# A Mamba-style scan over 16 states: one DVE scan for each pair of states, with one product for each pair

**Trace summary.** How to read it: one execution, slowest core, us unless ns; L and a number is a source line. 1 busy time by engine, 2 the same in 40 slices (tenths; PEclk the granted TensorE clock), 3 DMA queues, 4 the chain that set the end, 5 groups by cost and what they waited for, 6 DMA issues and landing times. The chain is left out here.

```text
span 745.2 us, 8900 instructions; the slowest of 8 cores (731.7 to 745.2 us)
## 1 busy us (share of the span) xinstructions
PE 617.4 (83%) x2206; PEld 321.3 (43%) x2206; DVE 644.4 (86%) x1439; ACT 429.3 (58%) x934; POOL 431.7 (58%) x200
## 2 busy tenths in 40 slices
PE   4999989998427779688798898888888689997897
PEld 3634444588203334333354344344343345453543
DVE  6999986589327999999999999999999999997632
ACT  2831024666336677678678778678678678761110
POOL 1160002354317978878879878878878878871100
PEclk9999999999756896898879999999999889999899
DMA  8212331257969006000000002200002200006301
GB/s 266 76 56 86 85 85 60 82 192 189 173 107 191 32 16 211 32 3 27 31 1 30 32 0 87 88 2 29 32 3 98 101 0 30 0 1 199 101 29 42
DMA packets 31299, 54.18 MB, mean 73 GB/s; under 512 B 5456, under 2 KB 19280, under 8 KB 30864
## 3 DMA queue, kind: packets, MB, share of 16 engines
q1 hardware_dynamic: 30528, 51.05, 24.3%
q10 hardware_dynamic: 720, 2.58, 1.1%
HBM read 51.70 MB, written 1.92 MB: 72 GB/s over the span
## 5 line engine op out<-in xcount | busy, mean ns | idle before, releaser
L895 POOL TENSOR_TENSOR drive<-du,raw_bc 128x1280 f32<-128x1280 f32 (+1 forms) x129 | 340.6, 2655 | 64.2 <-DVE state L928 34.7
L928 DVE TENSOR_TENSOR_SCAN state<-full_decay,s,drive 128x320 f32<-128x320 f32 x256 | 225.0, 879 | 0.0
L830 ACT ACTIVATE warm_decay<-span,a_par 128x320 f32<-128x320 f32 x256 | 135.7, 530 | 119.1 <-DVE s4T L921 112.4
L1030 PE MATMUL y_ps<-prod,ident 128*128 128x320 f32 x256 | 108.4, 512 | 43.6 <-DVE prod L934 43.4
L921 DVE SCALAR_TENSOR_TENSOR s4T<-warm_decay,drive 128x320 f32<-128x320 f32 x256 | 120.5, 471 | 16.3 <-POOL drive L895 9.2
L832 ACT ACTIVATE full_decay<-span,a_par 128x320 f32<-128x320 f32 x256 | 131.3, 513 | 0.0
L608 PE MATMUL u_ps<-xnT,w_place 128*128 128x512 f32 (+1 forms) x304 | 113.9, 535 | 1.8 <-ACT raw_bc L275 1.8
L419 POOL TENSOR_TENSOR u_all<-u_all,w_place 128x378 f32<-128x378 f32 (+1 forms) x32 | 35.8, 1138 | 109.1 <-ACT w_place L328 109.1
L983 PE MATMUL dt_ps<-xnT,w_g_sb 128*128 128x320 f32 x256 | 92.4, 443 | 0.0
L1030 PEld LDWEIGHTS y_ps<-prod,ident 128*128 128x128 f32 x256 | 44.4, 204 | 110.6 <-DVE prod L934 95.1
L608 PEld LDWEIGHTS u_ps<-xnT,w_place 128*128 128x128 f32 x304 | 54.4, 198 | 58.1 <-issue 54.6
(11 more groups left out here) (217 smaller groups left out, 766.5 us busy)
## 6 DMA issues: line engine op xcount, KB each, us to landing
w_place<-in_w_u SPq DMA_DIRECT2D x32, 512.0 KB, 3.4
w_g_sb<-in_w_g SPq DMA_DIRECT2D x16, 512.0 KB, 3.4
w_place<-in_w_out SPq DMA_DIRECT2D x4, 1280.0 KB, 6.8
w_place<-in_w_out SPq DMA_DIRECT2D x3, 1024.0 KB, 5.7
w_place<-in_rows ACTq DMA_DIRECT2D x4, 512.0 KB, 6.3
w_a_sb<-in_w_a SPq DMA_DIRECT2D x1, 2048.0 KB, 11.4
w_b_sb<-in_w_b SPq DMA_DIRECT2D x1, 2048.0 KB, 17.1
raw_bc<-bc_scr SPq DMA_DIRECT2D x4, 372.0 KB, 8.8
```

Source lines behind the costliest of these rows:

```text
L830: act.activation(warm_decay, span[:, c % 2, rest], ACT.Exp, scale=a_par[:, k:k + 1]).then_inc(wexp_ok, 1)
L895: pool.tensor_tensor(drive[:, k % RING_U:k % RING_U + many], du[:, c % 2].unsqueeze(1).broadcast_to([P, many, TOK]), b_bc[:, n:n + many], ...
L928: dve.tensor_tensor_scan(state[k % 2], full_decay[k % 2], drive[:, k % RING_U, WARM:], s0[:, k % N:k % N + 1], ALU.mult, ALU.add).then_inc ...
L1030: pe.matmul(y_ps, ident[:], prod[k % RING_C], start=False, stop=(n == N - 1)).then_inc(sum_ok, 1)
```

**Starting point.**

- device time, median of 3 (lowest to highest): 754.65 us (749.42 to 755.8)
- profiled execution: own time / span of its slowest core: 746.94 us / 745.2 us
- spans of the 8 cores: 731.7 to 745.2 us
- busy over the span: PE, DVE, ACT, POOL: 617.4, 644.4, 429.3, 431.7 us
- busy from 250 to 640 us (390 us): PE, DVE, ACT, POOL: 328.21, 387.60, 292.59, 324.82 us
- granted TensorE clock from 250 to 640 us: 0.93 of full speed
- TensorE's wait for products (`y_ps` L1030 <- DVE `prod` L934), 300 to 600 us: 31.3 us in 42 waits

**Task.**

```python
delta = softplus(dt @ Wdt.T + dt_bias)          # D = 2048 channels
def step(state, xs):                            # N = 16 states for each channel
    dA = jnp.exp(d_t[..., None] * A)
    state = dA * state + (d_t * u_t)[..., None] * B_t[:, None, :]
    y_t = jnp.einsum('bdn,bn->bd', state, C_t)
y = (y + u * D_param) * silu(gate); out = y @ W_out.T
```

**Patch.** Two states lie side by side as 642 columns: each state's 320 columns behind one more. In that extra column the step size is 1e30, so its Exp with a negative A is zero, and the drive there is `s0`; the scan therefore starts anew at it. The scan runs in place over its decays, in a PSUM tile of two banks, of which there are two. One product takes both states, and TensorE still does one sum a state, but signals once a pair. `drive` has three pair slots in a new order of columns, and the products two. The warm sums write over their own decays, in two buffers (one in PSUM, one in SBUF). `finish` comes directly after the first scan of the next chunk, ahead of the warm sums. `spans` follows the scan of states 10 and 11.

```diff
-        RING_U, RING_C = 6, 4
+        RING_U, RING_C, PAIR = 3, 2, 2
...
+        PARTED = PAIR * (1 + FULL)
+        drive = sb("drive", [P, RING_U, 2, PARTED])
...
+        warm_decay = [ps("warm_decay", [P, 512])[:, 0:WARM], s4_room[:, 0:WARM]]
+        pair_bank = [ps(f"pair{x}", [P, PAIR * 512]) for x in range(2)]
+        states = [bank[:, 0:PARTED] for bank in pair_bank]
+        by_state = lambda p: states[p % 2].rearrange("p (n t) -> p n t", n=PAIR)
...
+            def factors(p):
+                c = p // PAIRS
                 act.wait_ge(r_ok, c + 1)
+                for x in range(PAIR):
+                    k = PAIR * p + x
+                    need(act, warm_ok, k - 1)
+                    act.activation(warm_decay[x], span[:, c % 2, rest], ACT.Exp, scale=a_par[:, k:k + 1]).then_inc(wexp_ok, 1)
+                need(act, prod_ok, p - 1)
+                for x in range(PAIR):
+                    k = PAIR * p + x
+                    act.activation(by_state(p)[:, x], span[:, c % 2, parted_step], ACT.Exp, scale=a_par[:, k:k + 1]).then_inc(fexp_ok, 1)
...
-                    need(pool, scan_ok, k + many - RING_U)
-                    pool.tensor_tensor(drive[:, k % RING_U:k % RING_U + many], du[:, c % 2].unsqueeze(1).broadcast_to([P, many, TOK]),
-                                       b_bc[:, n:n + many], ALU.mult).then_inc(drive_ok, many)
+                    p, x = divmod(k, PAIR)
+                    need(pool, scan_ok, p + 1 - RING_U)
+                    to = drive_of(p)[:, :, x:x + many, 1:]
+                    steps_u = two(du[:, c % 2]).unsqueeze(2).broadcast_to([P, 2, many, WARM])
+                    rows = b_bc[:, n:n + many].rearrange("p n (x t) -> p x n t", x=2)
+                    pool.tensor_tensor(to, steps_u, rows, ALU.mult).then_inc(drive_ok, many)
                     if n == SPANS_AT + 2 and c + 1 < DC:
                         steps_times_u(c + 1)
...
+                decay = warm_decay[k % PAIR]
+                dve.scalar_tensor_tensor(out=decay, in0=decay, scalar=1.0, in1=warm_drive(k),
+                                         op0=ALU.mult, op1=ALU.mult, accum_out=s0(k)).then_inc(warm_ok, 1)
+
+            def scan(p):
+                dve.wait_ge(warm_ok, PAIR * (p + 1))
+                dve.wait_ge(fexp_ok, PAIR * (p + 1))
+                dve.tensor_tensor_scan(states[p % 2], states[p % 2], drive[:, p % RING_U, 1], 0.0, ALU.mult, ALU.add).then_inc(scan_ok, 1)
+
+            def product(p):
+                n = PAIR * (p % PAIRS)
+                dve.wait_ge(scan_ok, p + 1)
+                need(dve, sum_ok, p - RING_C + 1)
+                dve.tensor_tensor(prod[p % RING_C], by_state(p)[:, :, 1:], c_bc[:, n:n + PAIR], ALU.mult).then_inc(prod_ok, 1)
...
             for c in range(DC):
-                for n in range(N):
+                for n in range(0, N, PAIR):
                     k = N * c + n
-                    scan(k)
+                    p = k // PAIR
+                    scan(p)
+                    if n == 0 and c:
+                        finish(c - 1)
                     if n == SPANS_AT and c + 1 < DC:
                         spans(c + 1)
-                    if k + 1 < STEPS:
-                        warm(k + 1)
-                    product(k)
+                    if k + PAIR < STEPS:
+                        for x in range(PAIR):
+                            warm(k + PAIR + x)
+                    product(p)
...
-                    pe.wait_ge(prod_ok, k + 1)
-                    pe.matmul(y_ps, ident[:], prod[k % RING_C], start=False, stop=(n == N - 1)).then_inc(sum_ok, 1)
+                    if n % PAIR == PAIR - 1:
+                        p = k // PAIR
+                        pe.wait_ge(prod_ok, p + 1)
+                        for x in range(PAIR):
+                            mm = pe.matmul(y_ps, ident[:], prod[p % RING_C][:, x], start=False, stop=(n == N - 1 and x == PAIR - 1))
+                        mm.then_inc(sum_ok, 1)
```

More of the change, by code:

```diff
@@ L684, in scan_part @@
         s4T, w_out, w_last, partial = keep["s4T"], keep["w_out"], keep["w_last"], keep["partial"]
-        RING_U, RING_C = 6, 4
-        span = sb("span", [P, 2, WARM + WARM + FULL])
-        rest, warm_step, step = slice(0, WARM), slice(WARM, 2 * WARM), slice(2 * WARM, 2 * WARM + FULL)
-        both_steps = slice(WARM, WARM + TOK)
+        RING_U, RING_C, PAIR = 3, 2, 2
+        PAIRS = N // PAIR
+        APART = 1.0e30
+        span = sb("span", [P, 2, WARM + WARM + 1 + FULL])
+        rest, warm_step, step = slice(0, WARM), slice(WARM, 2 * WARM), slice(2 * WARM + 1, 2 * WARM + 1 + FULL)
+        parted_step = slice(2 * WARM, 2 * WARM + 1 + FULL)
+        both_steps = lambda c: span[:, c % 2, WARM - 1:].rearrange("p (x t) -> p x t", x=2)[:, :, 1:]
         sp_tmp = sb("sp_tmp", [P, TOK])
         du = sb("du", [P, 2, TOK])
-        drive = sb("drive", [P, RING_U, TOK])
-        s0 = sb("s0", [P, N])
+        PARTED = PAIR * (1 + FULL)
+        drive = sb("drive", [P, RING_U, 2, PARTED])
+        drive_of = lambda p: drive[:, p % RING_U].rearrange("p x (n t) -> p x n t", n=PAIR)
+        warm_drive = lambda k: drive_of(k // PAIR)[:, 0, k % PAIR, 1:]
+        s0 = lambda k: drive_of(k // PAIR)[:, 1, k % PAIR, 0:1]
         s_gate = sb("s_gate", [P, FULL])
@@ L699, in scan_part @@
         s4_room = s4T[:].rearrange("p k t -> p (k t)")
[L700 to L710, removed]
+        g_sig = keep["w_place"][:, W_PLACE - FULL:]
+        own_prod = sb("prod", [P, PAIR, FULL])
+        prod = [s4_room[:, WARM:WARM + PAIR * FULL].rearrange("p (x t) -> p x t", x=PAIR), own_prod[:]]
+        warm_decay = [ps("warm_decay", [P, 512])[:, 0:WARM], s4_room[:, 0:WARM]]
+        pair_bank = [ps(f"pair{x}", [P, PAIR * 512]) for x in range(2)]
+        states = [bank[:, 0:PARTED] for bank in pair_bank]
+        by_state = lambda p: states[p % 2].rearrange("p (n t) -> p n t", n=PAIR)
         dt_ps = ps("dt_ps", [P, 512])[:, 0:FULL]
@@ L788, in step_sizes @@
                 x, to = (0, step) if half == FULL_SLOTS else (1, warm_step)
-                t = sp_tmp[:, to.start - both_steps.start:to.stop - both_steps.start]
+                t = sp_tmp[:, WARM:] if half == FULL_SLOTS else sp_tmp[:, 0:WARM]
                 if part == "x":
@@ L822, in diagonal @@
             def diagonal(c):
-                need(act, sum_ok, N * (c - 2) + 1)
+                need(act, sum_ok, PAIRS * (c - 2) + 1)
                 act.activation(d_diag[:, c % 2], ident[:], ACT.Copy, scale=d_par[:, c:c + 1]).then_inc(diag_ok, 1)
-            def factors(k):
-                c = k // N
+            def factors(p):
+                c = p // PAIRS
                 act.wait_ge(r_ok, c + 1)
[L829 to L832, removed]
+                for x in range(PAIR):
[6 more added lines that the diff above has]
+                    act.activation(by_state(p)[:, x], span[:, c % 2, parted_step], ACT.Exp, scale=a_par[:, k:k + 1]).then_inc(fexp_ok, 1)
             def unit_out(j):
@@ L846, in unit_out @@
                     act.copy(partial(at), two(unit_ps[:])).then_inc(unit_cp, 1)
-            act.wait_ge(sc_set, 2)
+            act.wait_ge(sc_set, 4)
             for part in ("x", "abs", "exp", "ln"):
@@ L856, in _ @@
                     k = N * c + n
-                    if k + 1 < STEPS:
-                        factors(k + 1)
+                    if n % PAIR == 0 and k + PAIR < STEPS:
+                        factors(k // PAIR + 1)
                     if c + 1 < DC:
@@ L880, in steps_times_u @@
                 need(pool, drive_ok, N * (c - 1))
-                pool.tensor_tensor(du[:, c % 2], span[:, c % 2, both_steps], u_all[:, c], ALU.mult).then_inc(du_ok, 1)
+                pool.tensor_tensor(two(du[:, c % 2]), both_steps(c), two(u_all[:, c]), ALU.mult).then_inc(du_ok, 1)
             for c in range(DC):
@@ L905, in spans @@
                     dve.wait_ge(half, 3 * c + 3)
-                steps = span[:, c % 2, both_steps]
-                dve.scalar_tensor_tensor(out=steps, in0=steps, scalar=0.0, in1=sp_tmp[:], op0=ALU.max, op1=ALU.add).then_inc(dl_add, 1)
+                steps = both_steps(c)
+                dve.scalar_tensor_tensor(out=steps, in0=steps, scalar=0.0, in1=two(sp_tmp[:]), op0=ALU.max, op1=ALU.add).then_inc(dl_add, 1)
                 dve.wait_ge(dl_add, c + 1)
                 if c == 0:
-                    dve.tensor_tensor(du[:, 0], steps, u_all[:, 0], ALU.mult).then_inc(du_ok, 1)
+                    dve.tensor_tensor(two(du[:, 0]), steps, two(u_all[:, 0]), ALU.mult).then_inc(du_ok, 1)
                 dve.tensor_tensor_scan(span[:, c % 2, WARM - 2::-1], ones[:, 0:WARM - 1],
@@ L941, in finish @@
             def finish(c):
-                dve.wait_ge(sum_ok, N * (c + 1))
+                dve.wait_ge(sum_ok, PAIRS * (c + 1))
                 dve.wait_ge(g_used, c + 1)
                 dve.tensor_tensor(u_all[:, c, WARM:], y_ps, s_gate[:], ALU.mult).then_inc(y_ok, 1)
```

(26 more changed lines are left out.)

**Estimate beforehand.** The prediction took DVE to bound the recurrence. Pairing would save about 24 us and waits for GpSimd give back 16 us, a net 8 us, so 746.5 us was expected, between 737 and 757.

**After the run.** Run time went up by 26.2%.

The changed kernel takes 949.58 us (median of 4 executions, 946.35 to 978.44) against 752.03 us for the kernel before (747.28 to 755.8): a ratio of 1.2617, 95% interval 1.2506 to 1.2727. 746.5 us was forecast. The execution of 978.44 us ran with half of the cores at a lower granted clock, and the ratio leaves it out.

A forecast was written before the change was run, and what follows sets the result against it.

The forecast's parts named there:

- the term of the two warm sums in the price of a pair: On DVE in the recurrence, each pair's two warm sums were priced at 0.80 us together, 0.40 us each as before.
- A pair of states takes 2.99 us instead of 3.18 us, which saves 24 us: DVE's recurrence: one fixed part of scan (0.12 us) and product (0.07 us) goes per pair; 128 pairs save about 24 us.
- Once a chunk DVE waits for GpSimd, which prepares the next chunk, and this gives back 16 us: Before state 14's warm sum: GpSimd needs 4.8 to 4.9 us, DVE 3.8; about 1.1 us wait in each of 15 chunks.
- ScalarE and TensorE keep up: Beside DVE's recurrence: a pair's decays (about 2 us) fit in its 3 us; two product slots hold as many states as before.
- The named way to a slower kernel: GpSimd's drive takes 3.3 instead of 2.64 us and bounds the chunk; near 765 us. Chance of over 1% slower: 0.12.
- 24 - 16 = 8 us saved: Whole kernel: pairing's saving on DVE less its waits for GpSimd, giving about 746.5 us.

**Why the prediction was wrong.**

**The main cause.** The change put the odd states' warm decay into SBUF, where the second input `drive` lies too. A VectorE instruction with two SBUF inputs waits for the end of the GpSimd instruction that is running. The odd warm sum went from 470 to 2192 ns, 128 times, 220 us, and the kernel from 752.03 to 949.58 us.

**What the runs show of it.** In the changed kernel each of the 108 odd sums that started beside a GpSimd instruction ended 0.34 to 0.36 us behind it; the 20 that met an idle GpSimd took 0.48 to 0.49 us. The kernel before, without pairs, with its odd decays moved to SBUF (each sum writing over its decay), took 910.25 us against 752.91 us. Halving GpSimd's instruction without taking work from it brought the sum's mean to 1274 ns and the changed kernel to 829.21 us. Moving only the odd sum's output to PSUM helped nothing (1994 ns, 957.06 us). With both decays in one PSUM buffer and the order of work adapted the kernel took 766.23 us. With both in PSUM in the change's own order, the output products of the first 14 chunks left out, it took 745.28 us against 755.44 us for the old kernel without them.

**The step that failed** was the term of the two warm sums in the price of a pair: the prediction kept them at 0.40 us each, 0.80 us together. The duration was carried over from a sum with its decay in PSUM to one with its decay in SBUF. Measured, from start to start, the second took 2.2 and 3.0 us beside two of the drives (517.04 to 519.21 us, 521.74 to 524.75 us) and 0.41 us when GpSimd has stopped (868.46 to 868.87 us). The diff showed the move; it was read as a matter of buffers, not of inputs. GpSimd was watched for how long it works, not for whom it holds up.

**A pair of states takes 2.99 us instead of 3.18 us, which saves 24 us: right, but for the odd sum.** With both decays in PSUM a pair took 2.97 us, 26 us in 128 pairs. The parts were off by little and both ways: the scan took 1.40 us from start to start, not 1.46, and the two sums 0.84 us, not 0.80. In the changed kernel itself a pair took 2.94 us where GpSimd was idle (scan to scan, 866.67 to 869.61 us). The scan over two PSUM banks had no extra price (1485 ns for 642 columns, 879 for 320), nor had the product (813 ns for 640 columns, 482 for 320).

**Once a chunk DVE waits for GpSimd, which prepares the next chunk, and this gives back 16 us: right in kind, a bit large.** The wait was put at 1.1 us a chunk. With both decays in PSUM it measured 0.8 us, 12 us in 15 chunks, because the du product and the drive behind it took 4.6 us, not 4.8 to 4.9. In the changed kernel itself the long odd sums give GpSimd time, and it shows hardly at all: the even sums waited 3.4 us in all for drives from 300 to 800 us.

**ScalarE and TensorE keep up: mostly right.** In the changed kernel DVE waited 4.7 us for TensorE's sums before `finish` from 300 to 800 us. A single such wait reached 2.48 us where both warm decays shared one PSUM buffer.

**The named way to a slower kernel** was that GpSimd's drive in its new column order would take 3.3 us. It took 2.71 us on average beside the long sums (2.66 us before), and 2.61 us in a row without them, so it is not the cause.

**The sum without the main cause** would have been 24 - 16 = 8 us saved. With both decays in PSUM and the output products left out, the change gained 10.2 us. That these lie so close is partly luck: the recurrence alone shrank by 14 us there (449.6 to 435.6 us), and the slowest core then took 6.8 us longer behind it. Beside the 8 us the forecast missed the price of one instruction, by 1.7 us, 128 times.

**What to carry to other kernels.**

When a buffer moves between PSUM and SBUF, list for each VectorE instruction that touches it how many of its inputs are now in SBUF. At two, look up what GpSimd is doing at that moment: the price is the rest of its instruction, and it shows as a longer busy time of VectorE, not as a wait. If neither input can stay in PSUM, shorter GpSimd instructions limit the price (829.21 against 949.58 us here). A place in the order where GpSimd is idle should too: the 20 sums that met an idle GpSimd took 0.48 to 0.49 us, but no run moved sums there on purpose.

**What the runs showed of the hardware.**

- The block ends with GpSimd's instruction and leaves only the work: the 108 sums that met one ended 0.34 to 0.36 us after it. One and the same instruction thus took from 479 ns (GpSimd idle) to 3093 ns.
- It works the other way too: a drive that follows another at once, and so begins while an odd sum still runs, is longer. Drives of 1280 columns take about 2.45 and 2.9 us by turns. In the changed kernel 31 of the shorter kind began beside an odd sum and took about 2.7 us; the other 33 took about 2.45 us. Four drives in a row took 11.09 us there (start, duration), against 10.57 us in the kernel before:

```profile
543.40 11.09 POOL L914 TENSOR_TENSOR drive<-du,raw_bc 128x1280 f32<-128x1280 f32 x4
```

- The kernel before may have had a case of it already. A 0.82 us scan with two SBUF inputs runs at 415.40 us, just ahead of GpSimd's du product at 415.45 us. That product of 640 columns took 2.11 us, where the two kinds of drives of 640 columns took 1.31 and 1.55 us undisturbed in the run with one state at a time. The difference is 0.56 to 0.80 us. The two instructions read different tensors, and no run took the scan away, so this is not shown.
- TensorE's granted clock was 0.78 from 250 to 830 us of the changed kernel, 0.93 in the same stage before, while its busy share fell from 84% to 68%. TensorE waited for DVE's products there, and nothing shows a cost of it in that stage. Behind the start of the last scan the clock was 0.91 against 0.95, and that stretch took 76.4 against 71.8 us.
